# Causal attention in steps of four heads instead of two

### Which function is being tuned?

```python
q = jnp.einsum('ntc,hdc->nhtd', x, w_q)
k = jnp.einsum('ntc,hdc->nhtd', x, w_k)
v = jnp.einsum('ntc,hdc->nhtd', x, w_v)
a = jnp.einsum('nhtd,nhsd->nhts', q, k) / jnp.sqrt(jnp.asarray(dk, x.dtype))
...
a = jnp.where(mask[None, None], jnp.asarray(-jnp.inf, a.dtype), a)
a = jax.nn.softmax(a, axis=-1)
y = jnp.einsum('nhts,nhsd->nthd', a, v)
y = y.reshape(y.shape[0], y.shape[1], -1)
return y @ w_o
```

### Which lines change?

The two-head step becomes a four-head step. Within one step TensorE does all work on the full array first, then the products of two pairs, then the scores of two pairs. Scores have four banks, transposes one, and v of both token tiles one bank and one copy. The once-a-batch work borrows a scores bank, the router runs a batch later (`gb`), the copy into `TOK` goes from ScalarE to GpSimd, and a 19th batch step is added. The diff, without removed lines (they stand in the kernel above) and cut to the new loops of GpSimd, ScalarE, VectorE and TensorE; the helpers that are new on ScalarE and VectorE hold the instructions of before.

```diff
-VW = M
-
-S_BANKS = ((0, 1), (2, 0), (1, 2), (0, 1), (2, 0), (1, 2), (0, 1), (0, 2))
-T_BANKS, QK_BANK, OUT_BANK, AV_BANK = (3, 4), 5, 6, 7
+QUADS = NPAIR // 2
+S_BANKS, T_BANK, QK_BANK, OUT_BANK, V_BANK = (0, 1, 2, 3), 4, 5, 6, 7
+ONCE_BANK = S_BANKS[1]
...
+                for q in range(QUADS):
+                    b, t = (hb, q - 1) if q >= 1 else (fb, QUADS - 1)
+                    for i in range(4):
+                        if has(b):
+                            pool.wait_ge(b_rinv, b * H + (4 * t + i + 1))
+                            pool.sem_inc(pool_waited)
+                            nc.gpsimd.tensor_scalar(pb[:, i, 0:P], pb[:, i, 0:P], rib[:, i, 0:1], 1.0,
+                                                    ALU.mult, ALU.mult)
+                            nc.gpsimd.tensor_scalar(pb[:, i, P:3 * P], pb[:, i, P:3 * P],
+                                                    rib[:, i, 1:2], 1.0, ALU.mult, ALU.mult).then_inc(b_p, 1)
+                        if more is not None:
+                            more(4 * q + i)
+                    if q == 0 and has(gb):
+                        pool.wait_ge(LN["F"]["s_out"], gb + (NB + 1))
+                        nc.gpsimd.tensor_copy(TOK[:, ds(TPB * gb, TPB), 0:D], LN["F"]["out"][:, v, :, :]).then_inc(r_tok, 1)
+                    if q == 1 and has(s):
                         rstd(LN["B"], s, u)
+                    if q == 3 and has(fb):
                         rstd(LN["F"], fb + NB, u)
...
+                for q in range(q0, q1):
+                    n = hb * NPAIR + 2 * q
+                    b, t = (hb, q - 1) if q >= 1 else (fb, QUADS - 1)
                     if has(b):
+                        exp(b, 4 * t)
                     if has(hb):
+                        qk_copy(n, 0)
+                    if has(b):
+                        exp(b, 4 * t + 1)
+                    if has(hb):
+                        act.wait_ge(b_v_ps, hb * QUADS + (q + 1))
+                        nc.scalar.copy(vb[:, v, :, q * M:(q + 1) * M],
+                                       PS[:, V_BANK, :].rearrange("p (t c) -> p t c", t=TPB)).then_inc(b_v, 1)
+                    if has(b):
+                        exp(b, 4 * t + 2)
+                    if q == 1 and has(gb):
+                        router_copy(gb + NB, v, ONCE_BANK)
+                    if q == 3 and has(s):
                         act.wait_ge(b_xT_ps, s + 1)
+                        nc.scalar.copy(one_pass(xh[:, u, :]), PS[:, ONCE_BANK, 0:M]).then_inc(b_xT, 1)
+                    if has(hb):
+                        qk_copy(n + 1, 1)
+                    if has(b):
+                        exp(b, 4 * t + 3)
+                    bb, pair = (hb, 2 * q - 3) if q >= 2 else (fb, 2 * q + 5)
+                    if has(bb):
+                        y_copy(bb, pair, T_BANK)
+                    if has(b):
+                        y_copy(b, 2 * t, QK_BANK)
...
+                for q in range(q0, q1):
+                    b, t = (hb, q - 1) if q >= 1 else (fb, QUADS - 1)
+                    bb, pair = (hb, 2 * q - 3) if q >= 2 else (fb, 2 * q + 5)
+                    for i in range(2):
+                        if has(b):
+                            maximum(b, 4 * t + i)
+                        if has(bb):
+                            pT_copy(bb, 2 * pair + i, T_BANK)
+                    for i in range(2):
+                        if has(b):
+                            reciprocal(b, 4 * t + i)
+                            maximum(b, 4 * t + 2 + i)
+                    if q == 2 and has(fb):
                         dve.wait_ge(b_out_ps, fb + 1)
                         nc.vector.tensor_tensor(X[:, ds(TPB * fb, TPB), :],
                                                 PS[:, OUT_BANK, 0:TPB * D].rearrange("p (t d) -> p t d", t=TPB),
                                                 X[:, ds(TPB * fb, TPB), :], ALU.add).then_inc(b_x, 1)
+                    if has(b):
+                        pT_copy(b, 4 * t, T_BANK)
+                        pT_copy(b, 4 * t + 1, S_BANKS[0])
+                    if q == 2 and has(gb):
+                        logits(gb + NB, TPB * gb, ONCE_BANK)
+                    if q == 3 and has(s):
+                        dve.wait_ge(b_xT, s + 1)
+                        nc.vector.tensor_tensor(one_pass(xl[:, u, :]), PS[:, ONCE_BANK, 0:M], xh[:, u, :],
+                                                ALU.subtract).then_inc(b_xl, 1)
+                    if has(b):
+                        reciprocal(b, 4 * t + 2)
+                    if q == 0 and has(s):
+                        if fixed(s) and s in (0, GB):
+                            dve.wait_ge(gathered[s // GB], 16)
+                        combine(TPB * s, b_comb)
+                    if q == 0 and has(gb):
+                        dve.wait_ge(r_tok, gb + (NB - 1))
+                        norm_apply(LN["F"], gb + NB, TPB * gb, v)
+                    if q == 1 and has(s):
+                        dve.wait_ge(b_comb, s + 1)
+                        bn_stats(LN["B"], s, TPB * s, u)
+                        bn_aggr(LN["B"], s, u)
+                        norm_var(LN["B"], s, u)
+                    if q == 2 and has(s):
+                        wait(dve, b_xT_ps, s - 1)
+                        norm_apply(LN["B"], s, TPB * s, u)
+                    if q == 3 and has(fb):
                         dve.wait_ge(b_x, fb + 1)
                         bn_stats(LN["F"], fb + NB, TPB * fb, u)
                         bn_aggr(LN["F"], fb + NB, u)
                         norm_var(LN["F"], fb + NB, u)
                     if has(b):
+                        reciprocal(b, 4 * t + 3)
...
+                def qk_project(p, x_):
+                    for w in range(2):
+                        last = split(PS[:, QK_BANK, w * M:(w + 1) * M],
+                                     [w_[:, w, p * P:(p + 1) * P] for w_ in (WQKh, WQKl)], x_)
+                    last.then_inc(b_qk_ps, 1)
+                def transposes(b, hh, bank):
+                    pe.wait_ge(b_p, b * H + (hh + 1))
+                    for c in range(3):
+                        last = tr(PS[:, bank, c * P:(c + 1) * P], pb[:, hh % 4, c * P:(c + 1) * P], ident)
+                    last.then_inc(b_pT_ps, 1)
+                def product(b, pair, bank):
+                    for c, (k0, a0, a1) in enumerate(((0, 0, M), (P, M, 3 * P))):
+                        for i in range(2):
+                            hh = 2 * pair + i
+                            last = mm(PS[i * DK:(i + 1) * DK, bank, k0:M],
+                                      vb[:, v if b is hb else u, c, hh * DK:(hh + 1) * DK],
+                                      pT[:, hh % 4, a0:a1], start=c == 0, stop=c == 1, skip_group_check=True)
+                    last.then_inc(b_av, 1)
+                def scores(n, half):
+                    pe.wait_ge(b_qk, n + half + 1)
+                    wait(pe, b_exp, 2 * (n + half) - 2)
                     for q0, k1, c0 in ((0, P, 0), (P, M, P)):
                         for i in range(2):
                             r = slice(i * DK, (i + 1) * DK)
+                            last = mm(PS[:, S_BANKS[2 * half + i], c0:c0 + k1], qk[r, half, 0, q0:q0 + P],
+                                      qk[r, half, 1, 0:k1], start=True, stop=True)
                     last.then_inc(b_s_ps, 1)
+                for q in range(q0, q1):
+                    n = hb * NPAIR + 2 * q
+                    b, t = (hb, q - 1) if q >= 1 else (fb, QUADS - 1)
+                    bb, pair = (hb, 2 * q - 3) if q >= 2 else (fb, 2 * q + 5)
+                    x_ = (xh[:, v, :], xl[:, v, :])
+                    if has(bb):
+                        wait(pe, b_y, bb * NPAIR + (pair - 1))
+                        transposes(bb, 2 * pair, T_BANK)
                     if has(hb):
+                        if q == 0:
                             pe.wait_ge(b_xT, hb + 1)
                             pe.wait_ge(b_xl, hb + 1)
                         wait(pe, b_y, n - 3)
+                        qk_project(2 * q, x_)
+                    if has(bb):
+                        pe.wait_ge(b_pT, bb * H + (2 * pair + 1))
+                        transposes(bb, 2 * pair + 1, T_BANK)
+                    if has(hb):
+                        wait(pe, b_v, hb * QUADS + q)
+                        for i in range(TPB):
+                            last = split(PS[:, V_BANK, i * M:(i + 1) * M], [a[:, i * P:(i + 1) * P] for a in x_],
+                                         [w_[:, q * M:(q + 1) * M] for w_ in (WVBh, WVBl)])
+                        last.then_inc(b_v_ps, 1)
+                        pe.wait_ge(b_qk, n + 1)
+                        qk_project(2 * q + 1, x_)
+                    ob, k0, slot = (hb, 0, v) if q == 3 else (fb, 2 * q + 2, u)
+                    if has(ob):
+                        if q == 3:
+                            wait(pe, b_x, ob)
+                        pe.wait_ge(b_y, ob * NPAIR + (k0 + 2))
```

(222 more changed lines are left out.)

31 lines of the change are left out of this document (7 added, 24 removed).

### What did one profiled run look like?

How to read it: one execution, slowest core, us unless ns; L and a number is a source line. 1 busy time by engine, 2 the same in 40 slices (tenths; PEclk the granted TensorE clock), 3 DMA queues, 4 the chain that set the end, 5 groups by cost and what they waited for, 6 DMA issues and landing times. The chain is left out here.

```text
span 984.9 us, 24722 instructions
## 1 busy us (share of the span) xinstructions
PE 843.6 (86%) x6756; PEld 706.2 (72%) x6756; DVE 645.8 (66%) x2713; ACT 557.7 (57%) x2089; POOL 441.0 (45%) x755
## 2 busy tenths in 40 slices
PE   5888665399979999999999979989999999538993
PEld 4676555399967778777877857867877787538993
DVE  4888866166647776776767687667667666615665
ACT  2444343166657766776676656666667666315661
POOL 3333362555534444443434424674444444074552
PEclk9999777599979999999999999999999999768996
DMA  9900012302010000000000000001000000021214
GB/s 335 320 14 0 9 36 78 105 32 78 32 52 2 1 2 2 2 2 2 1 2 1 0 1 2 18 29 62 0 1 0 0 2 1 4 99 41 78 35 144
DMA packets 25936, 40.05 MB, mean 41 GB/s; under 512 B 4656, under 2 KB 17584, under 8 KB 24816
## 3 DMA queue, kind: packets, MB, share of 16 engines
q1 hardware_dynamic: 20848, 28.76, 9.0%
q0 software_dynamic: 4992, 10.27, 3.2%
HBM read 20.58 MB, written 18.43 MB: 40 GB/s over the span
## 5 line engine op out<-in xcount | busy, mean ns | idle before, releaser
L378 POOL TENSOR_SCALAR pb<-pb,rib 128x128 f32<-128x128 f32 x256 | 96.0, 375 | 307.1 <-DVE rib L789 306.0
L804 DVE CUSTOM_DVE_ANT_0 PS<-PS,CST 128x128 f32<-128x128 f32 (+1 forms) x512 | 167.8, 389 | 62.0 <-PE PS L1022 49.6
L473 ACT ACTIVATE yT<-PS,w1b 128x128 f32<-128x128 f32 x368 | 105.3, 369 | 115.7 <-remote 48.1
L503 ACT COPY qk<-PS 128x512 f32<-128x512 f32 x128 | 75.1, 587 | 155.6 <-PE PS L880 155.6
L334 POOL DMA_INDIRECT yt_dram<-XY x92 | 97.8, 1063 | 82.0 <-DVE XY L737 78.4
L840 DVE COPY pT<-PS 128x384 f32<-128x384 f32 x256 | 130.6, 551 | 1.8 <-PE PS L1033 1.1
L1022 PE MATMUL PS<-qk 64*128 64x128 f32 (+1 forms) x1024 | 120.0, 353 | 8.2 <-ACT pb L520 6.6
L520 ACT ACTIVATE pb<-PS,nbb 128x256 f32<-128x256 f32 x256 | 125.3, 490 | 0.0
L380 POOL TENSOR_SCALAR pb<-pb,rib 128x256 f32<-128x256 f32 x256 | 123.2, 481 | 0.0
L1001 PE MATMUL PS<-yT 128*128 128x128 f32 x736 | 102.9, 285 | 20.8 <-ACT yT L473 12.8
L1033 PE MATMUL PS<-CST,pb 128*128 128x128 f32 x768 | 110.8, 277 | 10.8 <-POOL pb L380 9.9
(11 more groups left out here) (129 smaller groups left out, 1769.8 us busy)
## 6 DMA issues: line engine op xcount, KB each, us to landing
xs_dram<-XY SPq DMA_DIRECT2D x4, 1483.5 KB, 13.4
XY<-xs_dram SPq DMA_DIRECT2D x4, 1225.5 KB, 6.1
W1S<-in_W SPq DMA_DIRECT2D x1, 2048.0 KB, 20.9
W2S<-in_W SPq DMA_DIRECT2D x4, 512.0 KB, 7.7
out_dram<-X SPq DMA_DIRECT2D x8, 256.0 KB, 4.4
yt_dram<-XY POOLq DMA_INDIRECT x92
XY<-xs_dram SPq DMA_DIRECT2D x4, 258.0 KB, 2.7
xs_dram<-TOK,POS POOLq DMA_INDIRECT x64
```

Of the source, the lines that this page charges most:

```text
L473: last = nc.scalar.activation(hT[:, v, c, :], PS[:, v, c * P:(c + 1) * P], ACT.Gelu, bias=w1b1[:, v, F + c:F + c + 1])
L804: last = nc.vector.tensor_tensor_reduce(ps, ps, CST[:, m:m + c1 - c0], -SCALE_B, HIGHEST, ALU.add, ALU.min, nbb[:, hh % 4, c0 // P:c0 // P ...
```

### How long did it take before?

| | value |
|---|---|
| time, median of 3 | 985.27 us |
| profiled execution: time, span | 987.06 us, 984.9 us |
| busy in the span: PE, PEld | 843.6 us (86%), 706.2 us (72%) |
| busy in the span: DVE, ACT, POOL | 645.8, 557.7, 441.0 us |
| two exponentials of a head (ACT, L518 and L520) | 382 and 490 ns |
| two divisions of a head (POOL, L378 and L380) | 375 and 481 ns |
| copy of q and k (ACT, L503) | 587 ns |
| indirect DMA, issue on GpSimd (L334) | 1063 ns |

### What happened to the run time?

The edit saved 1.7% of the run time.

The kernel after the change takes 968.14 us (median of 4 runs, 967.66 to 969.42), the kernel before 984.91 us in the same session (983.47 to 986.58). The ratio is 0.9831, 95% interval 0.9812 to 0.985: 16.8 us less.

What follows compares the result with a forecast made beforehand. TensorE was taken to set attention b's pace, with each step timed by the chain from scores to next scores: 4 x 7.75 + 1.3 = 32.3 us a batch, 1.9 less, times 16 30 us, minus 3: 958 us, range 932 to 990.

Steps and rivals of the forecast that it cites:

- fewer changes of the array's shape: Attention b: TensorE sets the pace; halving changes between full array, 64 columns and 64 rows saves 45 us at most.
- The ceiling of 45 us, 0.70 us for four heads: Attention b: loader idle 0.18, 0.19 and 0.33 us per pair; halving these changes saves 0.70 us, 64 times.
- The chain through a step, 7.75 us, and 32.3 us a batch: Attention b: scores, four maxima, four copies, next scores near 7.75 us; four steps plus 1.3 us make a batch.
- TensorE's own 7.2 us a step: Attention b, four-head step: TensorE's own work would allow about 7.2 us, below the chain's 7.75.
- 16 batches times 34.2 - 32.3 = 1.9 us: Attention b: a batch falls from 34.2 to 32.3 us, 1.9 less; times 16, 30 us.
- The 3 us taken off for scatters and drain: Attention b: 3 us of gain lost to scatters (1.06 us each) between awaited divisions and to the added drain step.
- The strongest way to a slower kernel, longer handoffs on the chain: Attention b: some six handoffs each cost 0.12 us more; step 8.45, batch 35.1, kernel 1003 us; slower by over 0.3%: 0.24.

### Why was the prediction right in direction and too large?

**The main cause, as forecast: fewer changes of the array's shape.** The prediction held that TensorE sets the pace in attention b, and that the idle time of its weight loader at each change between full array, 64 columns and 64 rows is what the new order saves. That held. A kernel with two small full-array transposes per step placed so that the array changes shape four times more took 1017.2 us. With the same transposes inside the full-array work it took 981.9 us. The work is equal, and the changes of shape alone cost 35.2 us, 0.138 us each. The Trainium skill (TensorEngine Tiling (Array Packing), Key Properties) says that changing the tiling mode drains TensorE; the trace agrees, with 0.17 us of idle loader ahead of the 64-row scores and 0.33 us ahead of the full array. Undoing the single copy of v left the time between the first and last residual addition at 499.86 us, against 499.84, so that part of the change brings nothing. What the four banks for scores, the later router and the longer stretch of unrolled batches bring by themselves was not tested.

**The ceiling of 45 us, 0.70 us for four heads: about right.** It was read from three idle times of the loader per pair. With VectorE's copies of the transposed probabilities cut to a third in both orders, so that the products read zeros for the rest, the new order is 38.1 us faster than the old. A plain batch (without routing, scatters or a return of the loops) then takes 31.07 us instead of 33.70, which is 0.66 us less for four heads. The 0.138 us a change from the test above would give only 0.41 for three changes; why it is smaller was not tested.

**The chain through a step, 7.75 us, and 32.3 us a batch: right to 0.2 us, in part by luck.** The prediction followed the scores through four maxima and four copies to the next scores, and let this chain alone set the step. A plain batch takes 32.49 us. VectorE's last copies of a step ended 7.1 us after the scores began, where about 6.8 was forecast. But the chain is not alone in setting the step, as the next point shows.

**TensorE's own 7.2 us a step: too small.** With the copies cut, a step still takes 31.07 / 4 = 7.77 us, and TensorE hardly waits in it, so the chain held only about 0.4 us of each step after the change. The forecast's own saving gives nearly this figure: a plain batch before took 33.96 us, 8.49 for four heads, and 0.70 less is 7.79. No row gave the 7.2. Cutting the copies saved 24.7 us there and 3.8 us before the change: the wait for VectorE's copies is a new one. The same page of the Trainium skill (TensorEngine Tiling (Array Packing), PSUM Bottleneck) warns that after tiling has made TensorE four times as fast, the copying out of PSUM may become the bottleneck. Here TensorE gained far less, and these two numbers show only a step that way, since TensorE's own work still sets most of the time.

**The step that failed: 16 batches times 34.2 - 32.3 = 1.9 us.** The forecast gave every batch the same gain. The 34.2 us was the mean of all 15 intervals between residual additions, one for each batch. It holds the routing, the scatters (indirect DMAs that write rows to memory) and the places where the loops go round, which the change does not shorten. A plain batch took 33.96 us before and 32.49 after, so the gain of one is 1.47 us: about 0.2 of the 0.4 missing came from this mean and 0.2 from the 32.3. Ten of them gained 14.7 us. Four batches disturbed by routing, scatters or loop returns took 150.16 us before and 150.87 after; they gained nothing. The last interval grew by 1.1 us. From the first projection to the first residual addition the time fell by 4.0 us, where the prediction counted one more batch of 1.9. The sum is 16.8 us, against a forecast of 27.

Measured against plain batches, which is an estimate, the 16 scatters cost about 3 us before and 6 after, and the last interval 1.1 more. The 3 us taken off for scatters and drain were thus about right. The routing cost about 7.5 us before and 9.7 after; that it would take back its batch's gain was missed. VectorE's loops return three times in attention b before and twice after, since it now runs two more batches unrolled. A return made its batch 1.2 to 1.4 us longer than a plain one before, and 2.45 us after (35.33 and 35.14 against 33.96, 34.94 against 32.49).

The 4.0 us at the start are not all saved work. Before the change the first 27 matmuls of the projections ran at the lower level of TensorE's clock, 1.2 GHz (starts 0.21 us apart, where they are 0.12 at the higher), after it only the first 15. Before, TensorE stood still for 2.78 us between its first two groups of scores; after, it went through its first 46 matmuls without a break. By the rows, the longer stretch at the lower level cost TensorE some 2.4 us more before (an estimate: 12 projections at 0.09 us, eight scores in 1.66 instead of 0.93, six transposes in 1.44 instead of 0.82). How much of it came through was not tested.

That the routing batch did not get shorter can be read from the trace. VectorE does the routing between two steps, and TensorE has only the full-array work of one step in hand. These are TensorE's rows after the change:

```profile
633.08 0.28 PE L912 MATMUL PS<-xh,WQKl 128*128 128x256 f32 x1
638.67 0.90 PE L1055 MATMUL PS<-CST,pb 128*128 128x128 f32 x3 [5.31 <-DVE pT L825]
...
639.79 0.41 PE L912 MATMUL PS<-WVBh,xl 128*128 128x256 f32 x1
640.01 0.41 PE L910 MATMUL PS<-WVBh,xh 128*128 128x256 f32 x1
```

TensorE projects q and k of one pair and then waits 5.31 us for a copy that stands behind the routing in VectorE's order, since the second transposes use the bank of the first. Before the change it had two banks for transposes, and its longest wait in the routing was 3.36 us. That the single bank is the reason for the longer wait was not tested.

**The strongest way to a slower kernel, longer handoffs on the chain, did not come about:** 32.49 us a batch, not 35.1.

### What carries over to other kernels?

Where TensorE is busy nearly all the time, look for idle time of its loader at changes between full array, 64 rows and 64 columns, and gather the work of one shape; here each change cost about 0.14 us. Gathering lengthens the path from scores to products within a step, so look at once at which engine's copies TensorE will now wait for, and try the same cut of those copies in both orders to price the new wait. Multiply a saving per batch only by the batches that have it: take the interval of a plain batch, and list those with routing, scatters or loop returns apart.

### What did the runs show of the hardware?

Where its loops go round, VectorE started nothing for 2.9 to 3.1 us with no wait in the profile: three times in attention b before the change and twice after. The first time after the change, TensorE waited 2.19 us for it. What VectorE did in that time was not tested. The row from VectorE's timeline after:

```profile
433.22 0.30 DVE L811 CUSTOM_DVE_ANT_0 PS<-PS,CST 128x128 f32<-128x128 f32 x1 [3.09 <-issue]
```

After TensorE's wait of 5.31 us in the routing, its matmuls started 0.21 to 0.22 us apart (639.79, 640.01) where they otherwise start 0.12 apart: the granted clock was at its lower level, 1.2 GHz. Over the stretch around it the clock was 0.77 of full speed (the column before the last two):

```profile
628.00:643.00 15.00, 7.23 (x54) 6.42 (x53) 11.77 (x50) 4.92 (x21) 3.57 (x8) 0.77 0.00 0
```
